# A message stage in a four-layer graph network: source rows normalised on ScalarE, turned rows evacuated at the end of its step

## The chip, the cores and the metric

The kernel runs on one core of a Trainium2 chip. The metric is the device time of one execution in microseconds (us), as the median of several runs. Engines are called as in the profile: PE is TensorE's matmul, PEld its weight load, DVE is VectorE, ACT is ScalarE, POOL is GpSimd, SP is SyncE, which only issues DMA transfers here. L1638 is line 1638 of the kernel. Each engine runs its own instructions strictly in program order, and the engines meet only through semaphores.

## What is computed

There are 100000 nodes with 96 features and 25000 edges, sorted by target `dst`. Four message-passing layers follow each other, each of the form `x = x + layer(relu(layernorm(x)))`. The change is in the third:

```python
h = relu(layernorm(x))
node_feat = mlp(h, W_node, ...)          # mlp: batchnorm(relu(h @ W + b)), affine g, beta
edge_feat = mlp(edge_attr_4, W_edge, ...)
message   = mlp(concat([h[src], h[dst], edge_feat]), W_msg, ...)
x = x + segment_sum(message, dst) + node_feat
```

## The kernel before

The 25000 edges are cut into 50 groups of 500 (four tiles of 125 edges each, `GT = 4`, `EP = 125`). A stage is a `pipeline` of steps: at step k every engine does its part for several groups of different age, in an order written out by hand, and each part waits on semaphores (`ready`: its input is there; `free`: the buffer that it writes has been used). Rings have 4 slots, pairs 2, and a PSUM tile one.

**The message stage** makes the messages of the third layer and sums them per tile. For group k, in the steps k to k+3:

- POOL gathers the source rows `X`. SP loads the targets `ROW`, edge features `EF`, and, for a block of 1024 nodes per step, `FT` and `XN`; it stores what is finished. The target rows are in SBUF already (`U`, printed as `edge_rows`).
- DVE in step k: compares targets (`same_target`, L327), takes the statistics of the source and target rows (L267 to L276), inverts the deviation (L296), and normalises both halves into `C`: two subtractions (L1540) and one multiplication over both (L1542), which signals `s_c`. In step k+2 it makes the base row of group k in three operations: relu times a row of constants (L1763), plus a second row of constants (L1765), plus the target rows (L1767, signals `s_b`). In step k+3 it counts the message statistics (L1751). In between it adds two halves of a node block (`add_rows`, L1736).
- PE in step k+1: transposes `C` into the PSUM tile `pT` (`l_pt`, L1684). It may do so once `pT`'s former content is copied out (`s_h`). In step k+2 it multiplies (`l_pf` L1693, `l_pr` L1697 to L1699). In step k+3 it transposes the relu'd message (L1706) and sums per target (`l_pu`, L1714). Around the transposes of `C` stand two halves of a node block (`turn_rows`, `n_po`, L1673); the second half waits for DVE's `add_rows` of the first.
- ACT in step k+1, at its head: copies `pT` through a relu to `HT` (`l_ht`, L1638, signals `s_h`). Then it scales a node block (L1630), takes the root of group k+1's variance (L291), copies the message `RT` of group k-1 (L1647), its turned form `RN` of group k-2 (L1652) and the sums of group k-2 into `U` (L1657).

**The stage of the carries** comes later. Per group it adds sums that continue over a tile's edge, scales them, adds the base rows, and sends them out with POOL. DVE's chain there is L958, L1929, four times L1933, then L1935, which signals `s_x3`. SP waits for `s_x3` of group k-2 in step k before it goes on to the stores of that step and the loads of the next; PE's `place` (L951) waits for those loads.

Of the kernel before, what the change touches and what calls it, by code (L numbers as in the profile page):

```python
# [11 lines left out]
D = 96  # L12
# [99 lines left out]
def ready(eng, sem, at):  # L112

    eng.wait_ge(sem, at.n + 1)
# [19 lines left out]
def build(nc, A, out):  # L134
# [33 lines left out]
    with ctx:  # L168
# [3 lines left out]
        def pb(name, shape, c):  # L172
            return c.enter_context(nc.psum_tensor(name, shape, F32))
# [1353 lines left out]

        def stats_both(v, me, T, at, src_rows):

            one = lambda u: src_rows[:, u, :] if u < GT else U[:, bass.ds(GT * at.n + u - GT, 1), 0:D].rearrange("p a d -> p (a d)")  # L1530
            T.stats(v, me, one, EP, 2 * GT)
# [14 lines left out]
        with ExitStack() as c:  # L1546
# [10 lines left out]
            norm = [Norm(f"l2{k}", c, EP, 2 * GT) for k in range(2)]  # L1557
            pT = pb("l2_pt", [D, 2, 512], c)
# [24 lines left out]
            with nc.Block() as block:  # L1583
# [33 lines left out]
                @block.gpsimd  # L1617
                def _(pool):
                    gather_src(pool, X, x2, idx, s_staged, s_c, s_gat)

                @block.scalar
                def _(act):
# [10 lines left out]
                    def step(at):  # L1633
                        o = at.back(1)
                        if is_item(o, GR):
                            ready(act, s_t, o)
                            free(act, s_r, o, 2)
                            act.activation(HT[o.pair()][0:D, :, :], pT[:, :, 0:GE], ACT.Relu).then_inc(s_h, 1)  # L1638
# [15 lines left out]
                        if is_item(o, GR):  # L1654
                            ready(act, s_u, o)
                            ready(act, s_b, o)
                            act.activation(U[:, bass.ds(GT * o.n, GT), 0:D + 1], by_tile(pU, D + 1), ACT.Copy).then_inc(s_uc, 1)  # L1657
                    pipeline(act, GR, 3, step)

                @block.tensor  # L1660
                def _(pe):
# [14 lines left out]
                    def step(at):  # L1676
                        o = at.back(1)
                        turn_rows(o, 0, 0)
                        if is_item(o, GR):
                            ready(pe, s_c, o)  # L1680
                            free(pe, s_h, o, 1)
# [37 lines left out]
                def _(v):  # L1719
# [18 lines left out]
                    def step(at):  # L1738
# [14 lines left out]
                        if is_item(at, GR):  # L1753
                            apply_both(v, me, norm[at.pair()], at, X[at.slot], C[at.pair()], s_t, s_c)
                        add_rows(at.back(1), 1, 0)
                        o = at.back(2)
                        if is_item(o, GR):
# [6 lines left out]
                            me.settle()  # L1764
                            me.done(v.tensor_tensor(to, to, row(1), ALU.add))  # L1765
# [34 lines left out]
        with ExitStack() as c:  # L1800
# [20 lines left out]
            with nc.Block() as block:  # L1821
# [86 lines left out]
                def _(v):  # L1908
# [12 lines left out]
                    def step(at):  # L1921
# [3 lines left out]
                        if is_item(o, GR):  # L1925
# [6 lines left out]
                            for u in range(GT):  # L1932
                                me.done(v.scalar_tensor_tensor(W[k][:, u, :], affine[0:EP, 3, :], T[k][:, u, D:D + 1], W[k][:, u, :], ALU.mult, ALU.add))  # L1933
                            me.settle()
# [246 lines left out]
```

## Time and profile before

| | us |
|---|---|
| median of 3 runs (lowest to highest) | 3835.39 (3833.75 to 3843.37) |
| the profiled execution | 3844.71 |
| its span, first to last instruction | 3843.0 |
| DVE busy over the span | 2821.0 (73%) |
| PE busy over the span | 2679.5 (70%) |
| ACT busy over the span | 1552.5 (40%) |
| message stage | about 2130 to 2600 |
| stage of the carries of that layer | about 2610 to 3040 |

Shares of the whole span mix stages with different limits. What the change is worth has to be read in the two stages that it touches, from one step of each.

### The profile page before, as it was taken

How to read it: one execution, taken by the hardware profiler on the slowest of the kernel's cores; microseconds unless marked ns; L12 is line 12 of the kernel's file. 1: busy time of each engine (PE TensorE's matmuls, PEld its weight loads, DVE VectorE, ACT ScalarE, POOL GpSimd, SP SyncE). 2: the span in 40 equal slices, each digit the busy share in tenths (PEclk: the TensorE clock that was granted, in tenths of full speed). 3: DMA queues.
4: the chain of work that ended last, by engine and by line, in shares of the span. 5: the costliest groups of instructions: out<-in, count | busy, mean ns of one | idle time of the engine just before them, and what ended most of it. 6: DMA issues, size and time to landing. Idle time of an engine off the chain costs nothing. (4 is left out here: it accounts for less than half of the span.)

```text
span 3843.0 us, 68774 instructions
## 1 busy us (share of the span) xinstructions
PE 2679.5 (70%) x16255; PEld 2067.9 (54%) x16255; DVE 2821.0 (73%) x10751; ACT 1552.5 (40%) x3221; POOL 2373.4 (62%) x1826
## 2 busy tenths in 40 slices
PE   6668888774999688888887677783444278886332
PEld 1256777663666565565654455553333277776221
DVE  8868888874788699999997799883444388885332
ACT  0012222221445588888886344441111066663000
POOL 3587777776888677774322555543556555552787
PEclk9877888876777799999998799995555588886555
DMA  9556666667333477777764677765777532221222
GB/s 320 163 104 129 132 130 132 123 118 67 78 77 71 143 226 219 222 223 211 208 202 142 183 221 225 214 180 162 205 208 207 151 81 73 74 74 36 61 62 46
DMA packets 575757, 566.81 MB, mean 147 GB/s; under 512 B 409420, under 2 KB 465158, under 8 KB 574851
## 3 DMA queue, kind: packets, MB, share of 16 engines
q1 hardware_dynamic: 359425, 393.50, 36.7%
q0 software_dynamic: 185600, 85.32, 13.1%
q10 hardware_dynamic: 30594, 86.60, 6.6%
q14 instruction: 106, 0.87, 0.1%
q8 instruction: 32, 0.52, 0.1%
HBM read 344.66 MB, written 259.93 MB: 157 GB/s over the span
## 5 line engine op out<-in xcount | busy, mean ns | idle before, releaser
L536 POOL DMA_INDIRECT x_table<-l_tot,l_to x200 | 403.8, 2019 | 127.1 <-DMA x_table<-l_tot,l_to 66.8
L1283 POOL DMA_INDIRECT edge_rows<-x_table,dst_i x200 | 242.7, 1214 | 282.3 <-SPq L1255 195.0
L1871 POOL DMA_INDIRECT out_dram<-edge_rows,end_i x200 | 239.1, 1196 | 246.1 <-issue 156.1
L1524 POOL DMA_INDIRECT l_x<-x_table,l_idx x200 | 254.0, 1270 | 218.6 <-issue 188.1
L639 PEld LDWEIGHTS l_plook<-deg_h,l_hot 128*125 128x125 f16 x3200 | 322.0, 154 | 96.9 <-issue 96.6
L639 PE MATMUL l_plook<-deg_h,l_hot 128*125 128x196 f16 x3200 | 331.0, 272 | 45.3 <-DVE l_sq L764 31.1
L1524 POOL DMA_INDIRECT l_x<-out_dram,l_idx x200 | 245.8, 1229 | 181.3 <-issue 173.5
L518 POOL DMA_INDIRECT l_x<-in_x_dram,dst_i x200 | 249.9, 1249 | 141.1 <-DMA l_x<-in_x_dram,dst_i 76.7
L967 POOL DMA_INDIRECT out_dram<-l3b_o,l3b_idx x200 | 241.9, 1210 | 117.6 <-issue 112.7
L1359 PE MATMUL n_pt<-ident,n_c 128*96 128x128 f32 x1566 | 208.9, 277 | 128.2 <-ACT n_c L1337 123.9
L1337 ACT ACTIVATE n_c<-n_x,n_shift,n_rstd 128x96 f32<-128x96 f32 (+1 forms) x783 | 290.1, 458 | 11.5 <-DVEq L1434 11.5
L1032 POOL DMA_INDIRECT l_x<-x_table,l_idx x200 | 250.0, 1250 | 69.2 <-issue 51.3
L1270 POOL DMA_INDIRECT agg_table<-edge_rows,end_i x200 | 238.2, 1191 | 80.8 <-issue 76.8
L951 PE MATMUL l2b_pcar<-l2b_car,l2b_side 2*125 2x97 f32 x400 | 98.3, 422 | 246.9 <-DMA l2b_car<-carry_table 245.7
L1359 PEld LDWEIGHTS n_pt<-ident,n_c 128*96 128x96 f32 x1566 | 170.1, 129 | 154.5 <-ACT n_c L1337 99.7
L651 PE MATMUL l_ptot<-l_msg,l_same 125*125 125x96 f32 x1000 | 162.7, 335 | 121.3 <-ACT l_msg L591 121.3
L1384 PEld LDWEIGHTS n_pz<-WsT,n_h 97*128 97x128 f32 x1566 | 208.2, 194 | 53.5 <-issue 2.7
L951 PEld LDWEIGHTS l2b_pcar<-l2b_car,l2b_side 2*125 2x125 f32 x400 | 87.5, 321 | 260.2 <-DMA l2b_side<-side_table 204.0
L1919 DVE TENSOR_TENSOR n2b_x<-n2b_po,n2b_x 128x384 f32<-128x384 f32 (+1 forms) x100 | 55.1, 556 | 234.1 <-PE n2b_po L1897 231.7
L951 PE MATMUL l3b_pcar<-l3b_car,l3b_side 1*125 1x104 f32 x400 | 99.5, 425 | 178.9 <-DVE l3b_t L958 168.6
L651 PEld LDWEIGHTS l_ptot<-l_msg,l_same 125*125 125x125 f32 x1000 | 153.7, 246 | 129.1 <-ACT l_msg L591 78.8
L1294 ACT ACTIVATE n_h<-n_pt 96x512 f32<-96x512 f32 (+1 forms) x392 | 208.7, 584 | 17.8 <-PE n_pt L1359 17.2
(280 smaller groups left out, 7526.1 us busy)
## 6 DMA issues: line engine op xcount, KB each, us to landing
n_x<-x_table SPq DMA_DIRECT2D x145, 384.0 KB, 3.2
x_table<-in_x_dram SPq DMA_DIRECT2D x16, 2343.8 KB
n_ag<-agg_table SPq DMA_DIRECT2D x97, 384.0 KB
x_table<-n_x SPq DMA_DIRECT2D x97, 384.0 KB
f_table<-n_f ACTq DMA_DIRECT2D x97, 384.0 KB, 3.8
agg_table<-zeros ACTq DMA_DIRECT2D x48, 768.0 KB, 4.7
l_row<-in_dst_dram SPq DMA_DIRECT2D x101, 244.1 KB
n2b_ft<-f_table SPq DMA_DIRECT2D x49, 384.0 KB
```

Of the source, the lines that this page charges most:

```text
L518: pool.indirect_dma_start(X[:, t, :], None, A["x"], bass.IndirectOffsetOnAxis(ap=dst_i[:, t:t + 1], axis=0)).then_inc(s_gat[g % R], 16)
L536: pool.indirect_dma_start(x1, bass.IndirectOffsetOnAxis(ap=to[g % R][:, u:u + 1], axis=0), TOT[g % R][:, u, :], None, compute_op=ALU.add). ...
L639: last = pe.matmul(plook[0:EP, u, k * LH:(k + 1) * LH], H[:, k, j, u * EP:(u + 1) * EP], deg_h[:, s, j, :], start=(j == 0 and s == 0), sto ...
L651: last = pe.matmul(ptot[k][:, i * D:(i + 1) * D], S[k][:, tri(j) + i * EP:tri(j) + (i + 1) * EP], MSG[k][:, j, :], start=(j == i), stop=(j ...
L951: last = pe.matmul(self.pcar[k][:, u * self.w:(u + 1) * self.w], self.side[at.slot][0:self.n, u * EP:(u + 1) * EP], self.car[at.slot][0:se ...
L967: pool.indirect_dma_start(table, bass.IndirectOffsetOnAxis(ap=idx[at.slot][:, u:u + 1], axis=0), rows[at.slot][:, u, :], None, bounds_chec ...
L1032: pool.indirect_dma_start(X[at.slot][:, u, :], None, x1, bass.IndirectOffsetOnAxis(ap=idx[at.slot][:, u:u + 1], axis=0)).then_inc(s_gat[at ...
L1283: pool.indirect_dma_start(U[:, t, 0:D], None, x2, bass.IndirectOffsetOnAxis(ap=dst_i[:, t:t + 1], axis=0)).then_inc(s_xd, 16)
L1337: last = act.activation(C1[T][0:P, g, :], X[o.slot][0:P, g, :], ACT.Relu, bias=shift[T][0:P, g:g + 1], scale=norm[T].rstd[0:P, g:g + 1])
L1359: last = pe.transpose(p[:, g // 4, (g % 4) * P:(g % 4 + 1) * P], C[at.pair()][0:P, g, :], ident[0:P, 0:P])
L1524: pool.indirect_dma_start(X[at.slot][:, u, :], None, table, bass.IndirectOffsetOnAxis(ap=idx[at.slot][:, u:u + 1], axis=0)).then_inc(s_gat ...
L1871: pool.indirect_dma_start(out, bass.IndirectOffsetOnAxis(ap=end_i[:, t:t + 1], axis=0), U[:, t, 0:D], None, bounds_check=top, oob_is_err=F ...
```

## The change

In the message stage the two halves of `C` part ways. DVE makes a column `shift` = -mean times 1/deviation for the source half (new L1535) and signals `s_m`; it goes on to subtract and multiply the target half alone (L1540, L1542) and signals `s_c`. ACT normalises the source half with four activations, one per tile of 125 edges, scale and bias a column each (new L1549), and signals `s_ca`. They stand at the head of ACT's step, where the copy of `pT` to `HT` stood, and that copy goes to the end of the step, behind the copy of the sums. PE's transposes wait for `s_c` and `s_ca`. POOL's gather into a slot waits for `s_ca` in place of `s_c`. The second row of constants leaves the base row in the message stage and is added in the stage of the carries instead.

```diff
+        def apply_half(v, me, T, at, C, shift, s_t, s_m, s_ca, s_c, reciprocal):
+            free(v, s_ca, at, 2)
+            if reciprocal:
+                T.invert(v, me, half_count(at), EP, 2 * GT)
...
+            me.done(v.scalar_tensor_tensor(shift[at.pair()][:, :], T.mean[:, 0:GT], -1.0, T.rstd[:, 0:GT], ALU.mult, ALU.mult))
+            me.settle()
+            v.sem_inc(s_m, 1)
+            free(v, s_t, at, 2)
+            over = lambda what: what[:, GT:2 * GT].rearrange("p (u a) -> p u a", a=1).to_broadcast([EP, GT, D])
+            me.done(v.tensor_tensor(C[:, GT:2 * GT, :], U[:, bass.ds(GT * at.n, GT), 0:D], over(T.mean), ALU.subtract))
+            me.settle()
+            v.tensor_tensor(C[:, GT:2 * GT, :], C[:, GT:2 * GT, :], over(T.rstd), ALU.mult).then_inc(s_c, 1)
+            ready(v, s_c, at)
+
+        def src_half(act, T, at, X, C, shift, s_t, s_m, s_ca):
+            ready(act, s_m, at)
+            free(act, s_t, at, 2)
+            for u in range(GT):
+                last = act.activation(C[:, u, :], X[:, u, :], ACT.Identity, bias=shift[at.pair()][:, u:u + 1], scale=T.rstd[:, u:u + 1])
+            last.then_inc(s_ca, 1)
...
-                    gather_src(pool, X, x2, idx, s_staged, s_c, s_gat)
+                    gather_src(pool, X, x2, idx, s_staged, s_ca, s_gat)
...
                     def step(at):
                         o = at.back(1)
                         if is_item(o, GR):
-                            ready(act, s_t, o)
-                            free(act, s_r, o, 2)
-                            act.activation(HT[o.pair()][0:D, :, :], pT[:, :, 0:GE], ACT.Relu).then_inc(s_h, 1)
+                            src_half(act, norm[o.pair()], o, X[o.slot], C[o.pair()], shift, s_t, s_m, s_ca)
                         affine_of(at, 0)
...
                             act.activation(U[:, bass.ds(GT * o.n, GT), 0:D + 1], by_tile(pU, D + 1), ACT.Copy).then_inc(s_uc, 1)
+                        o = at.back(1)
+                        if is_item(o, GR):
+                            ready(act, s_t, o)
+                            free(act, s_r, o, 2)
+                            act.activation(HT[o.pair()][0:D, :, :], pT[:, :, 0:GE], ACT.Relu).then_inc(s_h, 1)
...
                             ready(pe, s_c, o)
+                            ready(pe, s_ca, o)
                             free(pe, s_h, o, 1)
...
-                            apply_both(v, me, norm[at.pair()], at, X[at.slot], C[at.pair()], s_t, s_c)
+                            apply_half(v, me, norm[at.pair()], at, C[at.pair()], shift, s_t, s_m, s_ca, s_c, True)
...
                             me.done(v.scalar_tensor_tensor(to, by_tile(pF), 0.0, row(0), ALU.max, ALU.mult))
                             me.settle()
-                            me.done(v.tensor_tensor(to, to, row(1), ALU.add))
-                            me.settle()
                             v.tensor_tensor(to, to, U[:, bass.ds(GT * o.n, GT), 0:D], ALU.add).then_inc(s_b, 1)
...
                                 me.done(v.scalar_tensor_tensor(W[k][:, u, :], affine[0:EP, 3, :], T[k][:, u, D:D + 1], W[k][:, u, :], ALU.mult, ALU.add))
+                            me.settle()
+                            me.done(v.tensor_tensor(W[k][:, :, :], W[k][:, :, :], affine[0:EP, 1:2, :].to_broadcast([EP, GT, D]), ALU.add))
                             me.settle()
```

ACT, one step of the message stage and the first instruction of the next, before the change (`l_ht` is `HT`, `n_fa` the scaled node block, `l_w` the root, `l_rt`, `l_rn` and `edge_rows` the three copies):

```order
L1638 ACTIVATE l_ht<-l_pt 96x1000
L1630 ACTIVATE n_fa<-n_ft,node_ac 96x1024
L291 ACTIVATE l_w<-l_w,eps_col 125x8
L1647 ACTIVATE l_rt<-l_pr,msg_bias 96x500
L1652 ACTIVATE l_rn<-l_pn 125x4x96
L1657 ACTIVATE edge_rows<-l_pu 125x4x97
```

The same step with the change (`l_c` is the source half of `C`):

```order
L1549 ACTIVATE l_c<-l_x,l_shift,l_rstd 125x96 x4
L1656 ACTIVATE n_fa<-n_ft,node_ac 96x1024
L291 ACTIVATE l_w<-l_w,eps_col 125x8
L1671 ACTIVATE l_rt<-l_pr,msg_bias 96x500
L1676 ACTIVATE l_rn<-l_pn 125x4x96
L1681 ACTIVATE edge_rows<-l_pu 125x4x97
L1686 ACTIVATE l_ht<-l_pt 96x1000
```

The copy to `l_ht` stands behind the copy of the sums now, directly ahead of the next step's four activations.

DVE in the same stage, from the inverted deviation to the start of the next step, before:

```order
L296 RECIPROCAL l_rstd<-l_w 125x8
L1540 TENSOR_TENSOR l_c<-l_x,l_mean 125x384
L1540 TENSOR_TENSOR l_c<-edge_rows,l_mean 125x384
L1542 TENSOR_TENSOR l_c<-l_c,l_rstd 125x768
L1763 SCALAR_TENSOR_TENSOR l_base<-l_pf,affine 125x384
L1765 TENSOR_TENSOR l_base<-l_base,affine 125x384
L1767 TENSOR_TENSOR l_base<-l_base,edge_rows 125x384
L1512 COPY l_idx<-src_i 125x4
```

And with the change:

```order
L296 RECIPROCAL l_rstd<-l_w 125x8
L1535 SCALAR_TENSOR_TENSOR l_shift<-l_mean,l_rstd 125x4
L1540 TENSOR_TENSOR l_c<-edge_rows,l_mean 125x384
L1542 TENSOR_TENSOR l_c<-l_c,l_rstd 125x384
L1793 SCALAR_TENSOR_TENSOR l_base<-l_pf,affine 125x384
L1795 TENSOR_TENSOR l_base<-l_base,edge_rows 125x384
L1512 COPY l_idx<-src_i 125x4
```

Two large operations are gone, one is half as long, and one of 4 columns is new. The order of PE's instructions is the same in both kernels.

## Rows read from the trace of the kernel before

**Rows 1.** Busy time and granted clock in one stretch of each stage (in us).

```profile
core 0: us, PE busy (x) PEld busy (x) DVE busy (x) ACT busy (x) POOL busy (x), PEclk, DMA share, GB/s
2350.00:2400.00 50.00, 39.16 (x232) 26.69 (x231) 45.75 (x142) 22.39 (x34) 28.89 (x24) 0.97 0.75 221
2800.00:2900.00 100.00, 41.27 (x192) 35.96 (x192) 43.97 (x108) 14.40 (x12) 59.55 (x50) 0.50 0.74 209
```

**Rows 2.** ACT's copy to `HT`: durations (min/median/max ns), first and last start.

```profile
L1638 ACT ACTIVATE l_ht<-l_pt x50: 1000/1000/1003, 2143.0 to 2582.2; 96x1000 f32<-96x1000 f32 x50
```

**Rows 3.** Timeline of DVE, one step: start us, duration, instruction, [idle before].

```profile
2402.25 0.16 DVE L1512 COPY l_idx<-src_i 125x4 int32 x1
...
2406.53 0.19 DVE L296 RECIPROCAL l_rstd<-l_w 125x8 f32<-125x8 f32 x1
2406.75 0.56 DVE L1540 TENSOR_TENSOR l_c<-l_x,l_mean 125x384 f32<-125x384 f32 x1
2407.23 0.55 DVE L1540 TENSOR_TENSOR l_c<-edge_rows,l_mean 125x384 f32<-125x384 f32 x1
2407.81 0.96 DVE L1542 TENSOR_TENSOR l_c<-l_c,l_rstd 125x768 f32<-125x768 f32 x1
2408.81 0.56 DVE L1763 SCALAR_TENSOR_TENSOR l_base<-l_pf,affine 125x384 f32<-125x384 f32 x1
2409.40 0.56 DVE L1765 TENSOR_TENSOR l_base<-l_base,affine 125x384 f32<-125x384 f32 x1
...
2410.47 0.16 DVE L1512 COPY l_idx<-src_i 125x4 int32 x1
```

**Rows 4.** Timeline of PE, the same step.

```profile
2399.83 1.11 PE L1714 MATMUL l_pu<-l_rn,l_same 125*125 125x97 f32 x8 [0.73 <-ACT l_rn L1652]
2400.78 0.49 PE L1673 MATMUL n_po<-ident,n_fa 96*128 96x96 f32 x4
2401.11 1.02 PE L1684 MATMUL l_pt<-ident,l_c 125*96 125x125 f32 x8
2403.51 0.55 PE L1673 MATMUL n_po<-ident,n_fa 96*128 96x96 f32 x4 [1.38 <-DVE n_x L1736]
...
2408.59 1.11 PE L1714 MATMUL l_pu<-l_rn,l_same 125*125 125x97 f32 x8 [0.73 <-ACT l_rn L1652]
```

**Rows 5.** Timeline of ACT, the same step.

```profile
2398.73 0.67 ACT L1647 ACTIVATE l_rt<-l_pr,msg_bias 96x500 f32<-96x500 f32 x1 [1.37 <-PE l_pr L1699]
2399.30 0.48 ACT L1652 ACTIVATE l_rn<-l_pn 125x384 f32<-125x384 f32 x1
2401.08 0.50 ACT L1657 ACTIVATE edge_rows<-l_pu 125x388 f32 x1 [1.30 <-PE l_pu L1714]
2402.17 1.00 ACT L1638 ACTIVATE l_ht<-l_pt 96x1000 f32<-96x1000 f32 x1 [0.59 <-PE l_pt L1684]
```

**Rows 6.** Timeline of ACT in an earlier stage, which normalises rows by activations.

```profile
1700.34 2.96 ACT L1337 ACTIVATE n_c<-n_x,n_shift,n_rstd 128x96 f32<-128x96 f32 x8
```

**Rows 7.** Timeline of PE, three steps with long waits: the wait, and the next `l_pu`.

```profile
2313.46 0.55 PE L1673 MATMUL n_po<-ident,n_fa 96*128 96x96 f32 x4 [2.30 <-DVE n_x L1736]
...
2320.37 1.11 PE L1714 MATMUL l_pu<-l_rn,l_same 125*125 125x97 f32 x8 [0.86 <-ACT l_rn L1652]
...
2349.68 0.55 PE L1673 MATMUL n_po<-ident,n_fa 96*128 96x96 f32 x4 [2.37 <-DVE n_x L1736]
...
2354.90 1.11 PE L1714 MATMUL l_pu<-l_rn,l_same 125*125 125x97 f32 x8 [0.86 <-ACT l_rn L1652]
...
2430.07 0.55 PE L1673 MATMUL n_po<-ident,n_fa 96*128 96x96 f32 x4 [2.31 <-DVE n_x L1736]
...
2438.16 2.00 PE L1714 MATMUL l_pu<-l_rn,l_same 125*125 125x97 f32 x8 [0.58 <-ACT l_rn L1652]
```

**Rows 8.** Stage of the carries: SP's waits (us, times, longest), then its timeline.

```profile
SPq L247 <- DVE edge_rows L1935: 111.8, 45, 3.3
...
2807.86 0.30 SPq L1843 DMA_DIRECT2D keep_rows<-edge_rows  x1
...
2813.50 0.24 SPq L943 DMA_DIRECT2D l2b_car<-carry_table  x1
...
2825.76 0.30 SPq L1843 DMA_DIRECT2D keep_rows<-edge_rows  x1
```

More of the change, by code:

```diff
@@ L1526, in gather_src @@
             pipeline(pool, GR, 0, step)
+        def apply_half(v, me, T, at, C, shift, s_t, s_m, s_ca, s_c, reciprocal):
+            free(v, s_ca, at, 2)
+            if reciprocal:
+                T.invert(v, me, half_count(at), EP, 2 * GT)
+            else:
+                v.wait_ge(T.root_ready, half_count(at))
+            me.done(v.scalar_tensor_tensor(shift[at.pair()][:, :], T.mean[:, 0:GT], -1.0, T.rstd[:, 0:GT], ALU.mult, ALU.mult))
[13 more added lines that the diff above has]
+            last.then_inc(s_ca, 1)
         def stats_both(v, me, T, at, src_rows):
@@ L1557, in build @@
             norm = [Norm(f"l2{k}", c, EP, 2 * GT) for k in range(2)]
+            shift = [sb(f"l2_shift{k}", [EP, GT], c=c) for k in range(2)]
+            s_m, s_ca = sem("l2_scales_ready"), sem("l2_src_normed")
             pT = pb("l2_pt", [D, 2, 512], c)
```

## The prediction

> **What bounds the kernel now.** I read the windows first, to find the two stages that the change touches and which engine is full in them; then, for the message stage, the timelines of DVE, PE and ACT over one and the same step, to see who waits for whom; then the same engine rows where PE had waited long, for its clock; and last SP's waits in the stage of the carries.
>
> In the message stage DVE is busy 45.75 of 50 us, PE 39.16 and ACT 22.39 [rows 1]. The stage's mean step is (2582.2 - 2143.0) / 49 = 8.96 us [rows 2]. In a step without trouble DVE goes from its first instruction to the next step's first in 2410.47 - 2402.25 = 8.22 us, back to back [rows 3], while PE waits 1.38 us for DVE's addition and 0.73 us for ACT [rows 4], and ACT waits for PE most of the time [rows 5]. So DVE sets the step at 8.22. The other 0.74 us of the mean are steps in which PE fell to its lower clock, as will be seen below, and held DVE up in turn.
>
> In the stage of the carries DVE is busy 44 us in 100, the DMA engines 0.74 of the time, and PE's clock is the lower level, 0.50 [rows 1]. There SP waits for DVE's last operation, L1935, in every step: 45 waits, 2.5 us each [rows 8]. That is a chain through DMA latency, with DVE's five operations in it.
>
> **The change, part by part.** *DVE in the message stage.* Gone: the source half's subtraction, start to start 2407.23 - 2406.75 = 0.48; half of the multiplication, 0.96 for 768 columns against 0.56 for 384 of the same kind, 0.40; the addition of the constants, start to start with its settling like the L1763 ahead of it, 2409.40 - 2408.81 = 0.59 [rows 3]. New: the column `shift`, an operation of 4 columns with a settling, nearest to the reciprocal of 8 columns, 2406.75 - 2406.53 = 0.22 [rows 3]. DVE's own step falls by 1.25 to 6.97 us. Were DVE still the bound, this would be worth 1.25 x 48 = 60 us. (I count 48 full steps of the pipeline's 53, since the first and last lack parts.)
>
> *ACT.* Four activations of 96 columns are new. The same kind took 2.96 us for eight [rows 6]; with 0.46 for one that is 0.36 start to start, so four take 3 x 0.36 + 0.46 = 1.53 us. As busy time this fits easily (22 of 50 us now). What matters is where they stand.
>
> *The order on ACT.* This is the step on which the forecast rests. ACT now does, at the end of step k-1, the copy of the sums (it waits for `l_pu`, which is the **last** thing that PE does in its step k-1), behind it the copy to `HT`, and behind that, at the head of step k, the four activations. PE's step k begins with half a node block and then the transposes into `pT`, which need all of it: `s_h`, the copy to `HT`, because `pT` is a single tile, and `s_ca`, the four activations. Before, the copy to `HT` stood at the head of ACT's step, right after PE's transposes and beside PE's later work; PE needed it a step later, and nothing on ACT stood between PE's last matmul of one step and its transposes of the next. Now there is a ring of one step's length through PE and ACT with no slack in it:
>
> - `l_pu` starts, ACT's copy of the sums starts 2401.08 - 2399.83 = 1.25 later [rows 4, 5];
> - ACT's queue: an activation follows the one ahead 0.10 before that one's recorded end (0.67 long, next after 0.57 [rows 5]), so 0.50 - 0.10, then 1.00 - 0.10, then the four, 1.53: together 2.83;
> - the hand-over to PE: `l_rn` ends at 2399.78, `l_pu` starts at 2399.83 [rows 4, 5]: 0.05;
> - transposes to the second half of the node block: 2403.51 - 1.38 - 2401.11 = 1.02 [rows 4]; the wait of 1.38 for DVE in it goes, because DVE has been done with the first half for some 3 us by then;
> - from there to the next `l_pu`: 2408.59 - 2403.51 = 5.08 [rows 4].
>
> The ring is 1.25 + 2.83 + 0.05 + 1.02 + 5.08 = **10.23 us**, against 8.96. Other loops are shorter: DVE's own is 6.97; DVE waits in each step for `l_pu` of the group that used the slot of `S` (the compare, L327), which puts it behind the ring and not ahead. The scaled node block and the root stand behind the four activations, with some 3 us free before the message copy is due. The gather of X now waits for `s_ca` instead of `s_c`, of a group four steps back, three steps before its rows are needed; no cost.
>
> *PE's clock.* In the ring PE has nothing to do from the end of its half block (2400.78 - 2399.83 + 0.49 = 1.44 after `l_pu`'s start [rows 4]) to 4.13, a wait of **2.7 us in every step**, beside the 0.73 that it has already. From 2200 us on the trace of before has seven waits of 1.8 to 2.7 us at this place; the waits and what followed are shown for three [rows 7]. After 2.30 us the way from there to the next `l_pu` took 2320.37 - 2313.46 = 6.91 in place of 5.08, with some matmuls at half speed (+1.83); after 2.37 it took 5.22, no change; after 2.31 it took 8.09 (+3.01) [rows 7]. Of the seven, five were followed by slow matmuls. After the change the wait is as long as the longest of them and comes in each step, so the share lies between five in seven and all; I take the middle, 0.86, by +1.83: +1.57. The step becomes 10.23 + 1.57 = **11.8 us**. The Trainium skill's page "TensorE: Matmul & The Clock Gate", section "HAM oscillation — how this bites in real kernels", says that a wait which comes back in each turn of a loop can send the engine back to its lower clock in each turn, so that every burst starts slow. By it alone all steps would pay, and the time would be about 12 us higher than my sum; two of the seven waits here show that not each one does.
>
> Message stage: (11.8 - 8.96) x 48 = **+136 us**. Bounds: clock never lost, 1.27 x 48 = +61; each step as slow as the worst row, (10.23 + 3.01 - 8.96) x 48 = +205.
>
> A rule that speaks against moving this work at all is in "ScalarE: Activation LUTs", section "Rules for kernel authors": additions and multiplications belong on VectorE rather than ScalarE. The rows agree as to price (0.88 us on DVE, 1.53 on ACT); taken alone, as engine time of the one against the other, the move would cost 0.65 x 48 = 31 us. The ring above charges the whole 1.53, because of where it stands.
>
> *The constants in the stage of the carries.* One more operation of 125x384 with a settling, 0.59 [rows 3], ahead of L1935, so `s_x3` comes 0.59 later. SP waits for exactly this; behind that wait stand its two stores and the next step's loads, the carries' rows among them, for which PE's `place` waits, and behind it DVE again. In the rows SP passes `s_x3` at 2807.86, issues the carries' load at 2813.50, and passes the `s_x3` that this load leads to at 2825.76 [rows 8]: two steps for one turn, and two such turns interleaved. So 0.59 per turn is 0.30 per step, x 50 = **+15 us**. Bounds: 0, if the less crowded DMA engines (0.74 busy) answer sooner, and 0.59 x 50 = 30 if each step pays.
>
> Sum: +136 + 15 = **+151 us**. Against the profiled execution, 3844.7, that gives 3996; this execution lies 9 us above the median of the runs, 3835.4, so the time that I predict is 3835 + 151 = **3986 us**, slower by 3.9%.
>
> **The rivals.**
>
> *The ring closes, but PE keeps its clock.* Step 10.23, +61 + 15 = +76: about 3911. For it: one wait of 2.37 us passed without loss [rows 7]. Against it: five of seven did not, and here they come in each step.
>
> *The lower clock feeds itself.* Slower matmuls in each step as in the third pair of rows 7: +205 + 15 = +220: about 4055. For it: in the stage of the carries the clock stays at 0.50 throughout [rows 1]. Against it: there PE is busy 41%, here about 60%, and the bursts between the waits are long.
>
> *The ring does not bind, and DVE's saving is real.* The place is the copy to `HT` and the four activations between `l_pu` and the transposes, 2.43 us of the ring. If they cost PE less than 10.23 - 8.96 = 1.27 us less than I sum, the ring still slows; only below that does the kernel gain. Then the step is DVE's 6.97 plus the 0.74 of today's slow steps, 7.71: -60 + 15 = -45: about 3790. For it: DVE is the busiest engine by far [rows 1], and ACT has time. Against it: all parts of the ring are in program order on two engines, each with a row.
>
> *Nothing shows:* the ring loses about what DVE gains. No mechanism makes the two equal, so it gets little.
>
> **How the numbers follow.** The forecast (step 11 to 12.4, time 3930 to 4020) has 0.52; the ring at full clock 0.20 (3885 to 3930); the clock that stays low 0.15 (4020 to 4090); the gain 0.08; no change 0.05. The likeliest gives 3986. The range 3885 to 4060 leaves out the gain, no change and the upper part of the slow clock, about 0.19. The forecast's own range is 3930 to 4020. A difference of 0.3%, about 11.5 us, is what a measurement of this kernel can tell from none. By the cases: faster 0.08, same 0.05, slower 0.87.
>
> **What would show it.** In the profile after, right if: the copies to `HT` lie 10 to 12.4 us apart; PE's transposes L1714 (now `l_pt`) wait for ACT's `l_c` some 2.7 us in nearly every step, over 100 us in all, and no longer for DVE's addition; DVE's compare waits for `l_pu` in each step and its busy share falls; ACT's copy to `HT` follows the copy of the sums without idle time; the granted clock in the stage falls from 0.97 in the stretch shown to well under 0.9; the stage of the carries is 10 to 20 us longer. Wrong if: DVE is still back to back at about 7 us a step (then the ring is not one), or the step is about 10.2 with the clock near 1 (then the clock term fails), or if SP's waits in the stage of the carries shrink by as much as DVE's chain grew (then the last term is nothing).

## The result, and the profile after the change

The changed kernel takes **4062.98 us** (median of four runs, 4057.6 to 4078.5) against 3839.07 for the kernel before, measured beside it: a ratio of 1.0591, 95% interval 1.0557 to 1.0624. It is slower by 224 us; the forecast was 3986, 77 us less, with a range of 3885 to 4060. Executions of one kernel lie up to some 45 us apart, and the steps and rows below are those of one profiled execution each, so a small difference between kernels is read from the ratio of their times and not from the steps.

The loss lies in the message stage. This is ACT's copy to `HT` in the kernel after (durations min/median/max in ns, first and last start in us), the line that answers to [rows 2]:

```profile
L1686 ACT ACTIVATE l_ht<-l_pt x50: 981/989/991, 2132.3 to 2799.4; 96x1000 f32<-96x1000 f32 x50
```

A step is (2799.4 - 2132.3) / 49 = 13.61 us, against 8.96 before: 4.65 x 48 = 223 us, the whole difference. The next rows are PE's timeline over one step (the wait ahead of an instruction, and what ended it, in brackets) and answer to [rows 4]:

```profile
2415.93 1.11 PE L1744 MATMUL l_pu<-l_rn,l_same 125*125 125x97 f32 x8 [0.73 <-ACT l_rn L1676]
2416.88 0.49 PE L1702 MATMUL n_po<-ident,n_fa 96*128 96x96 f32 x4
2420.09 1.03 PE L1714 MATMUL l_pt<-ident,l_c 125*96 125x125 f32 x8 [2.71 <-ACT l_c L1549]
...
2421.53 1.88 PE L1723 MATMUL l_pf<-Wnode,l_ht 97*125 97x96 f32 x8
2423.21 1.87 PE L1727 MATMUL l_pr<-l_ht,Wmsg 96*96 96x500 f32 x2
2424.88 1.87 PE L1728 MATMUL l_pr<-l_ht,Wmsg 96*96 96x500 f32 x2
2426.54 1.66 PE L1729 MATMUL l_pr<-l_ef,Wc 96*96 96x500 f32 x2
2428.03 0.57 PE L1736 MATMUL l_pn<-ident,l_rt 96*125 96x96 f32 x4
2429.34 1.11 PE L1744 MATMUL l_pu<-l_rn,l_same 125*125 125x97 f32 x8 [0.73 <-ACT l_rn L1676]
```

ACT in that gap, which answers to [rows 5]:

```profile
2417.18 0.50 ACT L1681 ACTIVATE edge_rows<-l_pu 125x388 f32 x1 [1.30 <-PE l_pu L1744]
2417.58 0.99 ACT L1686 ACTIVATE l_ht<-l_pt 96x1000 f32<-96x1000 f32 x1
2418.46 1.53 ACT L1549 ACTIVATE l_c<-l_x,l_shift,l_rstd 125x96 f32<-125x96 f32 x4
```

The ring is there, part by part. ACT's copy of the sums starts 1.25 after `l_pu`; the copy to `HT` and the four activations follow without idle time; PE waits 2.71 us for them, and its transposes start 4.16 after `l_pu` (4.13 was summed). What comes behind is not as summed: `l_pf` and the three `l_pr` take 1.88, 1.87, 1.87 and 1.66 us; at full clock `l_pf` takes 1.04 and each `l_pr` 1.00 (rows of the filled wait, below). By `l_pn` and `l_pu` (0.57 and 1.11, as in the kernel before) PE is back at full speed. So it goes in two of three steps; in the third the transposes are slow too (1.87), and the step is 14.0 us long in place of 13.4. Waits between 2250 and 2700 us (us in all, times, longest) show the same wait in each of 33 steps, and DVE and ACT waiting for PE:

```profile
ACT l_rt L1671 <- PE l_pr L1729: 236.8, 33, 7.7
DVE l_same L327 <- PE l_pu L1744: 174.5, 33, 5.6
...
PE l_pt L1714 <- ACT l_c L1549: 89.4, 33, 2.7
```

The window (columns as in [rows 1]) has the granted clock at 0.71, where it was 0.97. That is a mean of the two levels, 0.5 and 1:

```profile
2400.00:2500.00 100.00, 74.31 (x312) 49.57 (x310) 49.17 (x170) 38.16 (x74) 38.44 (x32) 0.71 0.51 147
```

DVE, 46 of 50 us busy before, is at 49 of 100. In the stage of the carries DVE's last operation is now L1965; it comes every (3256.4 - 2847.5) / 49 = 8.34 us, against 8.27 for L1935 before ((3037.5 - 2632.2) / 49): +4 us in all.

### The profile page after: what moved, and what is told of

Read it like the earlier page. It is cut to its first block and busy times, and to the rows that moved or that the text cites. A ratio compares the mean times of both kernels' runs of the same rounds, so it can differ in the third digit from the quotient of the medians.

```text
span 4063.1 us, 69103 instructions
## 1 busy us (share of the span) xinstructions
PE 2820.2 (69%) x16255; PEld 2146.3 (53%) x16255; DVE 2784.8 (69%) x10751; ACT 1612.7 (40%) x3421; POOL 2370.8 (58%) x1826
## 5 line engine op out<-in xcount | busy, mean ns | idle before, releaser
L327 DVE TENSOR_TENSOR l_same<-l_row,dst_f 125x500 f32<-125x500 int32 x100 | 67.8, 678 | 247.6 <-PE l_pu L1744 243.1
```

## The experiments

My theory: the loss is the ring through PE and ACT, 10.2 us a step, and on top of it PE's lower clock, which the ring's wait brings about. The first rival: a slow stretch costs a fixed 1 to 2 us, as in [rows 7], and the rest is work (activations, DVE, loads). Later ones ask whether the kernel before was bound by DVE at all. Unless it is said otherwise, a step is worked out as above, from the first and last copy to `HT` of the profiled execution.

**The constants alone**, on the kernel before:

```diff
-                            me.done(v.tensor_tensor(to, to, row(1), ALU.add))
-                            me.settle()
...
+                            me.settle()
+                            me.done(v.tensor_tensor(W[k][:, :, :], W[k][:, :, :], affine[0:EP, 1:2, :].to_broadcast([EP, GT, D]), ALU.add))
```

> Edit: the kernel before, with only the row of constants moved from the message stage to the stage of the carries; ACT and the normalisation as before. If DVE sets the step of the message stage in the kernel before, its step falls by the 0.59 us of the removed addition, from 8.96 to about 8.4 us (x 48: -28 us), and the stage of the carries stays at 8.27 to 8.35 us a step (+4 us): about 3815 us, -24 us. Rival: the steps in which PE loses its clock take the gain back, since PE then waits no less; the step stays at 8.9 to 9.0 us and the time within 10 us of before. Second rival (the term as predicted, 0.30 us a step in the stage of the carries): its step becomes 8.55 us and half of the gain goes.

3829.05 us, ratio 1.0015 (1.0000 to 1.0030): no gain, where 24 us were expected, though DVE has 0.59 us less in each step. The step is 8.84, against 8.96 in the kernel before. DVE's compare now waits for the rows of targets, between 2200 and 2520 us 25 times, 20.4 us (10 times and 5.0 us in the kernel before):

```profile
DVE l_same L327 <- DMA l_row<-in_dst_dram: 20.4, 25, 1.5
```

So something stood close behind DVE. It need not be the rival's lower clock: the experiments on the kernel before, below, test that. The stage of the carries stayed at 8.28 a step.

**The copy alone.** The kernel before, with the copy to `HT` moved to the end of ACT's step and nothing else; DVE keeps all its work.

```diff
                     def step(at):
-                            act.activation(HT[o.pair()][0:D, :, :], pT[:, :, 0:GE], ACT.Relu).then_inc(s_h, 1)
                         affine_of(at, 0)
...
                             act.activation(U[:, bass.ds(GT * o.n, GT), 0:D + 1], by_tile(pU, D + 1), ACT.Copy).then_inc(s_uc, 1)
+                            act.activation(HT[o.pair()][0:D, :, :], pT[:, :, 0:GE], ACT.Relu).then_inc(s_h, 1)
```

> Edit: the kernel before, with only ACT's copy of pT to HT moved from the head to the end of its step; DVE normalises both halves as before. Ring theory: the ring through PE and ACT now has the copy in it but not the four activations, 1.25 + 0.40 + 1.00 + 0.05 + 1.02 + 5.08 = 8.80 us at full clock, above DVE's 8.22; PE waits 1.26 us before the transposes in each step, and some clock is lost: step 9.0 to 10.5 us, time 0 to +75 us. Rival (the place of the copy is harmless, all the loss comes from the four activations on ACT): step 8.9 to 9.0 us, time as before.

4031.24 us, ratio 1.0548 (1.0515 to 1.0580), step 12.73. Nine tenths of the change's loss (0.0548 of 0.0591), from one moved instruction, and more than any theory had. (The step and the rows are of an execution of 3993.93 us.) Its PE timeline shows how it begins (the transposes alone, the first steps, then two later ones):

```profile
2143.91 1.03 PE L1684 MATMUL l_pt<-ident,l_c 125*96 125x125 f32 x8 [1.23 <-ACT l_ht L1657]
2152.48 1.03 PE L1684 MATMUL l_pt<-ident,l_c 125*96 125x125 f32 x8 [1.23 <-ACT l_ht L1657]
...
2169.61 1.03 PE L1684 MATMUL l_pt<-ident,l_c 125*96 125x125 f32 x8 [1.23 <-ACT l_ht L1657]
2178.89 1.87 PE L1684 MATMUL l_pt<-ident,l_c 125*96 125x125 f32 x8 [1.64 <-ACT l_ht L1657]
2189.13 1.87 PE L1684 MATMUL l_pt<-ident,l_c 125*96 125x125 f32 x8 [1.34 <-ACT l_ht L1657]
...
2412.12 1.87 PE L1684 MATMUL l_pt<-ident,l_c 125*96 125x125 f32 x8 [1.03 <-ACT l_ht L1657]
2425.17 1.87 PE L1684 MATMUL l_pt<-ident,l_c 125*96 125x125 f32 x8 [1.33 <-ACT l_ht L1657]
```

At full clock the ring of this kernel turns in 8.57 us with a wait of 1.23, for several steps. Then comes a wait of 1.64, and behind it the transposes take 1.87 in place of 1.03, the steps 10.2 and later 12.9 to 14.3 us, with waits of 1.0 to 1.6. No later step is at full clock from end to end. PE does come back to full speed inside a step (`l_pu` takes 1.11 us in about every second one), but is slow again at the next transposes. What set off the first fall is not shown. The windows say the same:

```profile
2130.00:2200.00 70.00, 53.56 (x318) 39.25 (x317) 62.23 (x190) 30.36 (x47) 39.20 (x32) 0.95 0.76 224
2300.00:2400.00 100.00, 85.75 (x316) 59.76 (x315) 60.73 (x191) 30.10 (x46) 36.96 (x30) 0.57 0.48 144
```

**The wait filled.** The changed kernel, with seven matmuls whose result nobody reads ahead of PE's wait, in a PSUM bank of their own. This is work added.

```diff
+                            for _ in range(7):
+                                pe.matmul(pD[:, 0:ET], ident[0:EP, 0:D], dst_f[:, :], start=True, stop=True)
                             ready(pe, s_c, o)
                             ready(pe, s_ca, o)
```

> Edit: the changed kernel, with seven matmuls that compute nothing used (125x96 weights, 200 columns each, into a PSUM bank of their own) between the first half of the node block and the transposes, where PE waits 2.7 us in each step. At full clock they take about 2.4 us, so the ring of 10.23 us stays. If the missing 3.4 us of each step are PE's clock, lost because of the wait, the granted clock goes to near 1.0, the step falls from 13.6 to 10.2 to 10.7 us and the time from 4063 to about 3910, although PE does more. Rival (the matmuls are slow for another reason, such as ACT or DMA traffic beside them): the fill runs slow too, 4.8 us in place of the wait of 2.7, and the step grows to 15 us or more, the time to 4130 or more.

3885.49 us, ratio 1.0150 (1.0117 to 1.0184): 178 us below the changed kernel by the medians, about 170 by the two ratios. The step is 10.06 and the clock full, as a window and two rows of PE show:

```profile
2300.00:2400.00 100.00, 88.91 (x556) 68.36 (x555) 70.78 (x239) 51.02 (x99) 50.34 (x40) 1.00 0.69 200
...
2404.22 1.04 PE L1726 MATMUL l_pf<-Wnode,l_ht 97*125 97x96 f32 x8
2405.09 1.00 PE L1730 MATMUL l_pr<-l_ht,Wmsg 96*96 96x500 f32 x2
```

The ring summed from rows of before was 10.23. So of the 13.61, 10.1 to 10.2 are the ring and 3.4 to 3.6 the clock.

**The wait filled in part**, with three such matmuls in place of seven, so that some 1.7 us of it stay.

```diff
-                            for _ in range(7):
+                            for _ in range(3):
```

> Edit: the changed kernel with three instead of seven unused matmuls in PE's wait of 2.7 us, so that about 1.7 us of it stay at full clock. Theory A (a wait that comes back in every step, behind PE's own work, keeps the clock low whatever its length between 1.2 and 2.7 us, as the copy at the end showed): step 12.5 to 13.6 us, 4000 to 4063. Theory B (the loss grows with the length of the wait): step 10.3 to 11.5 us, 3910 to 3965.

3890.22 us from two executions, 3870.57 and 3909.87; ratio 1.0164 (1.0097 to 1.0231). The profile is of the second: step 10.77, granted clock 0.87 to 0.94. The step is the second theory's, the median lies below its range. Most of the gain is there, with a longer wait than the 1.23 of the kernel with the moved copy. The PE timeline shows a slow step and what follows it:

```profile
2425.72 1.03 PE L1717 MATMUL l_pt<-ident,l_c 125*96 125x125 f32 x8 [1.70 <-ACT l_c L1549]
2437.18 2.21 PE L1711 MATMUL n_pd<-dst_f,ident 125*96 125x200 f32 x6
2439.79 1.63 PE L1717 MATMUL l_pt<-ident,l_c 125*96 125x125 f32 x8 [0.40 <-issue]
2447.69 1.18 PE L1711 MATMUL n_pd<-dst_f,ident 125*96 125x200 f32 x6
2450.57 1.03 PE L1717 MATMUL l_pt<-ident,l_c 125*96 125x125 f32 x8 [1.69 <-ACT l_c L1549]
```

When the clock is low, the filling matmuls take 2.21 in place of 1.18 us, while ACT's four activations still take 1.53: the wait shrinks from 1.70 to 0.40, PE hardly pauses in that step, and the next one is at full clock. Here the slowness itself closes the wait. In the ring without a filling it can't: by as much as PE is late, ACT starts later, and the wait is 2.71 in every step. That the closing is what brings the clock back is argued from these rows; no run varies it alone.

**The copy in the middle.** The changed kernel, with the copy to `HT` behind the root, so that only the four activations stand between `l_pu` and the transposes; the ring is then 9.33.

```diff
                             norm[at.pair()].root(act, half_count(at), EP, 2 * GT)
...
+                            act.activation(HT[o.pair()][0:D, :, :], pT[:, :, 0:GE], ACT.Relu).then_inc(s_h, 1)
...
                             act.activation(U[:, bass.ds(GT * o.n, GT), 0:D + 1], by_tile(pU, D + 1), ACT.Copy).then_inc(s_uc, 1)
-                            act.activation(HT[o.pair()][0:D, :, :], pT[:, :, 0:GE], ACT.Relu).then_inc(s_h, 1)
```

> Edit: the changed kernel, with ACT's copy of pT to HT moved from the end of the step to the middle, behind the root; the four activations stay at the head. Ring theory: the ring keeps the four activations but loses the copy, 1.25 + 0.40 + 1.53 + 0.05 + 1.02 + 5.08 = 9.33 us at full clock, PE waits 1.8 us before the transposes, less clock is lost: step 9.4 to 11.5 us, time 3865 to 3965. Rival (the order on ACT is not what costs, the four activations are): step 13 us or more, time as the changed kernel's, 4063.

4048.93 us, ratio 1.0578 (1.0545 to 1.0611), step 13.16, clock 0.62:

```profile
2400.00:2500.00 100.00, 82.09 (x315) 56.37 (x314) 51.76 (x181) 40.01 (x73) 35.17 (x28) 0.62 0.48 144
```

A ring 0.9 us shorter gave 0.45 back. (Three of its steps are at full clock from end to end, 9.16 to 9.29 us long, close to the ring's sum.) I had again priced the clock by the length of the wait (1.82 here), and missed again. With waits of 1.2, 1.8 and 2.7 us in series the clock took 4.2, 3.8 and 3.4 us of each step: the shorter wait did not cost less. The number is the one that the rival had for "the four activations are what costs"; the next experiment speaks against that.

**The activations elsewhere.** All parts of the change, but the copy back at the head of ACT's step and the four activations late in the step of their own group, behind the copy of the turned message, so that none of them stands between `l_pu` and the transposes. The root goes ahead of the node block, since DVE's half of the work hangs on it.

```diff
                         if is_item(o, GR):
-                            src_half(act, norm[o.pair()], o, X[o.slot], C[o.pair()], shift, s_t, s_m, s_ca)
+                            act.activation(HT[o.pair()][0:D, :, :], pT[:, :, 0:GE], ACT.Relu).then_inc(s_h, 1)
...
+                        if is_item(at, GR):
+                            src_half(act, norm[at.pair()], at, X[at.slot], C[at.pair()], shift, s_t, s_m, s_ca)
```

> Edit: the changed kernel with another order on ACT: the copy of pT to HT at the head again, then the root, the node block, the message copy and its turned copy, then the four activations for this step's own group (not the step before's), then the copy of the sums. So the activations run while PE sums, and neither they nor the copy to HT stand behind PE's last matmul. Ring theory: the ring from the message copy over the turned copy and the four activations to the transposes is about 7.7 us; the step falls to what else is there, 8.2 to 8.8 us (target rows' load), PE's clock stays at 0.9 or more: time 3790 to 3830, 0 to -1% against before. Rival (activations on ACT beside PE's work are what slows PE): step 10 us or more, above 3900.

3830.35 us, ratio 1.0009 (0.9991 to 1.0027), step 9.19. The whole loss is gone: what cost 224 us is the place of the work on ACT, not the work. But no gain either. The profile, of an execution of 3845.93 us, has DVE, with 1.25 us less to do, waiting between 2200 and 2520 us for `l_pu` (35.1 us, 16 times) and for the target rows (25.1 us, 13 times, up to 3.4).

**Target rows a step earlier**, added to that kernel (SP issues their load one step ahead).

```diff
-                    def step(at):
+                    def load_row(at):
                         if is_item(at, GR):
                             free(sp, s_same, at, R)
                             sp_seen(sp)
                             sp.dma_start(ROW[at.slot][:, :], edge_row(A["dst"], at.n)).then_inc(s_row[at.slot], 16)
+                    load_row(At(0, 0))
+
+                    def step(at):
+                        load_row(at.back(-1))
+                        if is_item(at, GR):
```

> Edit: the same order on ACT as in the kernel with the activations behind the turned copy, and SP issues each group's target rows (l_row) one step earlier. If DVE in the kernel with the moved constants alone did not run faster because its compare waits for the target rows, this removes that wait: step 7.7 to 8.3 us, 10 to 40 us faster than the same kernel without it, 3770 to 3800. Rival (DMA traffic as a whole sets the step, 0.75 busy): no difference between the two.

3826.04 us, ratio 1.0007 (0.9988 to 1.0025): no difference between the two, as the rival had it. (The profiled executions are 27 us apart, so their steps, 9.19 and 8.75, are not to be compared.) The row waits are gone; DVE waits for `l_pu` 33 times instead (52.9 us), and ACT for `n_ft`, the load of the node block, 29 times (41.8 us), ahead of the copy `l_rn` that `l_pu` needs. Freed of one wait, the stage found another behind it.

**A filled wait in the kernel before**, to see whether the 0.74 us between DVE's 8.22 and the mean step of 8.96 is PE's clock: three unused matmuls ahead of PE's wait for DVE's addition.

```diff
+                        if is_item(o, GR):
+                            for _ in range(3):
+                                pe.matmul(pD[:, 0:ET], ident[0:EP, 0:D], dst_f[:, :], start=True, stop=True)
                         turn_rows(at.back(1), 0, 1)
```

> The kernel before, with three matmuls of 200 columns whose result nobody reads, between PE's transposes of C and the second half of the node block, where PE waits 1.38 us for DVE's addition in a clean step. All of the reference is still computed. Theory A (the change lost its time to PE's clock, and the kernel before has a small loss of the same kind, 8.96 us a step against DVE's own 8.22): the clock stays near 1.00 and the step falls to 8.2 to 8.4, 0.6 us x 48 = 25 to 35 us faster than before. Rival (the slow steps of before come from something else, such as late rows, and PE's clock only follows): the step stays at 8.9 to 9.0 and the time within 10 us of before.

3824.57 us, ratio 0.9997 (0.9977 to 1.0018), step (2567.6 - 2130.5) / 49 = 8.92 with the clock at 1.00:

```profile
2300.00:2400.00 100.00, 85.87 (x545) 63.47 (x545) 91.49 (x280) 44.33 (x67) 57.73 (x45) 1.00 0.77 226
```

The rival was right: the clock is repaired, the step is not. DVE's and SP's timelines show where the time goes. DVE's compare waits for the target rows:

```profile
2400.67 0.68 DVE L327 TENSOR_TENSOR l_same<-l_row,dst_f 125x500 f32<-125x500 int32 x1 [0.66 <-DMA l_row<-in_dst_dram]
```

and SP, which issues them, is slow at two of its issues and waits for DVE's second addition to the node block before it stores (35 times between 2200 and 2520 us, 33.1 us in all):

```profile
2399.00 2.57 SPq L1591 DMA_DIRECT2D l_row<-in_dst_dram  x1
2401.84 2.45 SPq L1594 DMA_DIRECT2D l_ef<-ef_table  x1
2405.45 0.38 SPq L1599 DMA_DIRECT2D out_dram<-n_x  x1
```

**The same in the kernel with rows ahead:** two unused matmuls ahead of `l_pu`.

```diff
                         if is_item(o, GR):
+                            for _ in range(2):
+                                pe.matmul(pD[:, 0:ET], ident[0:EP, 0:D], dst_f[:, :], start=True, stop=True)
                             ready(pe, s_nc, o)
```

> The kernel of e9_row_ahead with two unused matmuls of 200 columns ahead of PE's wait for the turned message (0.86 us long in a step at full clock, 1.6 us in a disturbed one). All of the reference is still computed. In e9_row_ahead two steps at full clock lay about 7.4 to 7.6 us apart, and the mean was 8.75 with a granted clock of 0.89 to 0.91. Theory A (the rest is clock): the clock goes to 0.98 or more and the step to 7.6 to 8.0, 35 to 55 us faster than before. Rival (PE is so full there that two more matmuls delay it by their own length, 0.7 us): step 8.6 to 9.2, within 15 us of before.

3821.24 us, ratio 0.998 (0.9957 to 1.0003), clock 0.98, step (2560.6 - 2134.4) / 49 = 8.70. The clock theory (7.6 to 8.0) missed here too; the step is the rival's. SP has no wait at all between 2200 and 2520 us: it issues back to back, the target rows for 2.99 and 3.55 us.

**Fewer bytes.** The kernel before with the three matmuls, and in the loop's steps only one of eight tiles of a node block's rows loaded. This leaves work out, and the third layer's output is then not the reference's.

```diff
+                            K = G if b.fixed else 1
-                            sp.dma_start(XN[b.slot][0:P, 0:G, :].rearrange("p g f -> p (g f)"), one_block(x2, b)).then_inc(s_xn[b.slot], 16)
+                            sp.dma_start(XN[b.slot][0:P, 0:K, :].rearrange("p g f -> p (g f)"), one_block(x2, b)[:, 0:K * D]).then_inc(s_xn[b.slot], 16)
```

> The kernel of e10_before_filled (before, with three unused matmuls; clock 1.00, and yet 8.92 us a step), in which the load of a node block's rows fetches, in the steps of the loop, one of eight tiles instead of all, 49 KB in place of 393 KB; the third layer's output is then not the reference's. The same instructions run on every engine. Theory C (the step of before is held at about 8.9 by the DMA side, which moves 222 to 226 GB/s there, about 2 MB a step: SP's issue of the target rows takes 2.3 to 2.6 us with full queues, and DVE's compare and ACT's node block wait for loads): with a sixth fewer bytes the issues shorten, DVE's compare waits no longer, and the step falls to DVE's own 8.2 to 8.4, 25 to 35 us off. Rival (the 8.9 comes from waits between SP and DVE with fixed delays, or from PE): the step stays at 8.8 to 9.0.

3804.78 us, ratio 0.9936 (0.9914 to 0.9957), step (2535.6 - 2122.9) / 49 = 8.42: 0.50 less for the same instructions, a little short of what was expected. DVE's waits for target rows are gone; it is busy 94.8 of 100 us, and SP's issues of the same rows are shorter:

```profile
2400.27 0.92 SPq L1591 DMA_DIRECT2D l_row<-in_dst_dram  x1
```

So at full clock the step was held by the transfers: with all bytes the stage moves 222 to 226 GB/s, with a sixth less 196 to 198, and only then does the step come near DVE's 8.22.

**Both:** the kernel with rows ahead and two matmuls, with that load cut in the same way.

```diff
+                            K = G if b.fixed else 1
-                            sp.dma_start(XN[b.slot][0:P, 0:G, :].rearrange("p g f -> p (g f)"), one_block(x2, b)).then_inc(s_xn[b.slot], 16)
+                            sp.dma_start(XN[b.slot][0:P, 0:K, :].rearrange("p g f -> p (g f)"), one_block(x2, b)[:, 0:K * D]).then_inc(s_xn[b.slot], 16)
```

> The kernel of e11_ahead_filled (all parts of the change, the four activations behind the turned rows, target rows loaded a step earlier, two unused matmuls; 8.70 us a step at a granted clock of 0.98), with the same load cut from 393 to 49 KB in the loop's steps, so that the third layer's output is not the reference's. Theory C (DMA side): SP, which has no wait left there and issues back to back, becomes faster, ACT's wait of 1.2 to 2.0 us for the node block goes, and the step falls to 7.4 to 7.9: 45 to 65 us less than e11_ahead_filled. Rival (PE and ACT set the step): it stays at 8.5 to 8.8.

3790.13 us, ratio 0.9889 (0.9868 to 0.9911), step (2525.1 - 2127.7) / 49 = 8.11. The direction held, 0.59 us a step; the size did not (7.4 to 7.9): SP's issue of the target rows still takes 2.88 to 3.49 us, PE is busy 91 to 96 of 100 us at a clock of 1.00, and DVE's compare waits for `l_pu` 34 times (24.1 us). Whether PE or what is left of the transfers holds the 8.11 stays open.

**A longer chain in the stage of the carries:** four more operations of 125x384 in DVE's chain of the changed kernel.

```diff
+                            for _ in range(4):
+                                me.settle()
+                                me.done(v.tensor_tensor(W[k][:, :, :], W[k][:, :, :], W[k][:, :, :], ALU.max))
```

> Edit: the changed kernel, with four more operations of 125x384 (maximum of a tile with itself, which leaves it as it is) in DVE's chain in the stage of the carries, behind the added constants: 2.4 us more ahead of what SP waits for. Read from the profile alone, by the step of that stage, 8.35 us in the changed kernel (8.27 before). Theory A (the term as predicted: the delay stands in a ring of two steps): +1.2 us a step, 9.5. Theory B (SP's store behind the wait is issued faster when it comes later, and takes up 0.9 us of delay at most per step; the rest goes into the ring): +0.7 us a step, about 9.0. Theory C (the DMA transfers alone set the step): no change up to 8.4 us.

A single execution, 4113.23 us; DVE's last operation of the chain comes every (3304.9 - 2840.0) / 49 = 9.49 us. The added operations in DVE's timeline:

```profile
3104.08 2.35 DVE L1966 TENSOR_TENSOR l2b_w<-l2b_w 125x384 f32<-125x384 f32 x4
```

2.35 us more in the chain cost 1.14 a step, half of it, as the first theory's turn of two steps has it (9.5); the second theory's 9.0 missed. Yet the first 0.59, the change's own, cost 0.07 and not 0.30. What took it up is not shown. One candidate is SP's issue of the node block's store, behind its wait for this chain; before, and after the change:

```profile
L1850 SPq DMA_DIRECT2D out_dram<-n2b_x x50: 521/1972/3786, 2633.2 to 3038.5; - x50
```

```profile
L1878 SPq DMA_DIRECT2D out_dram<-n2b_x x50: 379/1272/3727, 2848.5 to 3257.4; - x50
```

The median issue fell from 1.97 to 1.27 us as SP came later. Against it: with the longer chain the issue falls by as much again, to 0.55, and there almost nothing of the half is taken up:

```profile
L1878 SPq DMA_DIRECT2D out_dram<-n2b_x x50: 373/553/3560, 2841.1 to 3306.0; - x50
```

## Why the prediction was wrong

**Right: the ring.** Copy, activations, hand-over and PE's way, 10.23 us summed from [rows 4, 5, 6], against 10.06 with the clock restored. The wait of PE was forecast at 2.7 and is 2.71 in each step; DVE's compare falls behind `l_pu`; the activations cost 1.53.

**The step that failed: the price of PE's clock.** The prediction took "the middle, 0.86, by +1.83: +1.57" from the long waits of before, and measured is 13.61 - 10.23 = 3.38 us a step, 3.38 - 1.57 = 1.81 more, x 48 = 87 us. That is the miss of 77, less the 11 us too many for the carries. The mechanism held: a wait of 2.7 us in every step costs the clock. Mis-sized was this one term. A small part is the share: all 100 matmuls of L1727, two in each step, took 1.04 us, where one at full clock takes 0.58, so every step pays and not 0.86 of them (0.14 x 1.83 x 48 = 12 of the 87 us). The larger part is the price of one payment. Behind the wait of 2.30 in [rows 7], `l_pf` was still at full clock (1.04), and the last of the three `l_pr` was nearly back at it:

```profile
2314.71 1.59 PE L1697 MATMUL l_pr<-l_ht,Wmsg 96*96 96x500 f32 x2
2316.09 1.87 PE L1698 MATMUL l_pr<-l_ht,Wmsg 96*96 96x500 f32 x2
2317.76 1.33 PE L1699 MATMUL l_pr<-l_ef,Wc 96*96 96x500 f32 x2
```

That is 1.59 + 1.87 + 1.33 - 3.00 = 1.79 us lost. In the changed kernel `l_pf` and all three `l_pr` are slow, 1.88 + 1.87 + 1.87 + 1.66 - 4.04 = 3.24 us in the step shown above, and the transposes too in every third step. The third pair of [rows 7], +3.01, was counted only as far as an `l_pu` that was itself still slow (2.00). Why the clock stays low for longer in the ring is open.

The rows of before also came from another kind of wait. There PE waits for DVE, and while PE is slow DVE catches up. The same instruction in the step after the wait of 2.30 is this one:

```profile
2322.84 0.55 PE L1673 MATMUL n_po<-ident,n_fa 96*128 96x96 f32 x4 [0.17 <-DVE n_x L1736]
```

After each of the eight slow stretches between 2200 and 2560 us the next wait there is 0.17 to 0.21 us, and no new slow stretch follows at once. In the ring the wait is in series with PE: it comes back at 2.71 however slow PE was. This tells why the payments recur, not why one is larger; and the clock was back at full before that short wait, so the short wait did not bring it back.

The rival "the lower clock feeds itself", 4055 with a chance of 0.15, has the nearer price. Its mechanism is not what the trace of the changed kernel shows: PE returns to full speed in each step, ahead of `l_pu`, and loses it again at or behind the next wait. The argument against it, that PE is busy 60% in long bursts, did not hold as an argument against a high price: PE is busy 74 of 100 us at a clock of 0.71.

The Trainium skill's page "TensorE: Matmul & The Clock Gate", section "HAM oscillation — how this bites in real kernels", has a loop whose DMA wait returns in each turn and sends the engine back to its lower clock in each turn. The trace agrees, for a wait for ACT, that every step pays (the 1.04 us of L1727 above). By that rule alone the sum would have been 12 us higher; the price, taken from [rows 7], would still have been too small.

**Wrong without effect on the sum: what bounds the kernel before.** DVE's 8.22 is a step without trouble, but the other 0.74 is not PE's clock: with the clock at 1.00 the step is 8.92, and it takes fewer bytes to bring it to 8.42. So of the 1.25 us that DVE saves hardly anything could have been had: with 0.59 of it, and with all of it and no ring, the ratios are 1.0015, 1.0009 and 1.0007. The rival with a gain, 3790, was priced too well: with the ring gone the time is that of before.

**Too high: the carries.** +15 was forecast, +4 measured. The half per step fits the longer chain (1.14 of 2.35); the first 0.59 cost 0.07, and what took it up is open.

## What to carry to other kernels

Before work is moved on a helping engine, write down the ring that its new place closes: from the last thing that the busy engine hands over to the first thing that it needs back. Price a wait of PE by what happens to it when PE is slow: a wait for an engine that runs on meanwhile was nearly gone in the next step (0.17 to 0.21 us), one in series with PE came back at full length and cost the clock in each step. A price read from single slow stretches is then no middle value: here it was about half of what each step paid. And a busy share of 91% on DVE does not say that DVE's savings are time: look at what it waits for in the steps that are longer than its own work.

## What the runs showed of the hardware

- In the kernel with the moved copy, a wait of 1.23 us in a ring of 8.57 us was carried at full clock for several steps. After the first slow step, every later one was slow, at a mean granted clock of 0.55 to 0.60, with waits of 1.0 to 1.6 us.
- Three rings with waits of 1.2, 1.8 and 2.7 us lost 4.2, 3.8 and 3.4 us a step to the clock: the longest wait cost least.
- Seven matmuls that nobody reads, 2.5 us of work in a step, made the changed kernel some 170 us faster; in a stage held by transfers three of them gave nothing (ratio 0.9997), though the clock rose to 1.00.
- SP's issue of one and the same transfer took from 0.38 to 3.73 us within one stage (the store L1878 of the changed kernel). The issue of the target rows took 2.57 us in a step of the kernel with all bytes at 222 to 226 GB/s, and 0.92 us with a sixth of the bytes left out, at 196 to 198.
